# RWKV-style mixing and a top-2 expert layer on eight cores: weight pieces by single block, output tiles in a row, seven tiles summed on TensorE

**Profile.** The page is one execution under the profiler, slowest core; times in us unless marked ns, Lnnn a source line. Parts: engine busy times, 40 slices in busy tenths (PEclk is TensorE's granted clock), DMA queues, the critical chain, the costliest instruction groups (busy, mean ns, idle before and its releaser), DMA issues.

```text
span 509.8 us, 7402 instructions; the slowest of 8 cores (504.3 to 509.8 us)
## 1 busy us (share of the span) xinstructions
PE 410.0 (80%) x1994; PEld 179.3 (35%) x1994; DVE 249.1 (49%) x511; ACT 186.9 (37%) x276; POOL 121.2 (24%) x180
## 2 busy tenths in 40 slices
PE   0599889999899989989875099949999999930573
PEld 0144334444444444434432044414334444410110
DVE  1166764666566756677844013211332017578642
ACT  1022213444655455314634222213223235553353
POOL 8600070004300010307880000630000032224340
PEclk9999998999999999999997579979999999985565
DMA  7999999955999983283999947885544569976585
GB/s 129 191 172 170 160 161 169 191 108 142 233 236 222 239 169 103 49 139 145 183 254 239 156 98 166 224 214 141 125 125 125 151 154 229 318 234 239 173 249 194
DMA packets 76533, 90.71 MB, mean 178 GB/s; under 512 B 45640, under 2 KB 45640, under 8 KB 76496
## 3 DMA queue, kind: packets, MB, share of 16 engines
q0 software_dynamic: 21312, 46.18, 48.7%
q10 hardware_dynamic: 46832, 25.43, 20.0%
q1 hardware_dynamic: 8352, 18.63, 11.4%
HBM read 75.58 MB, written 33.82 MB: 215 GB/s over the span
## 4 chain that ended last, share of the span: by engine, by line
PE 63%; DMA 13%; DVE 8%; issue 5%; another core or an unknown queue 4%; POOL 3%; ACT 3%; ACTq 1%; DVEq 0%; POOLq 0%
PE pr L380 23%; PE psP L302 22%; PE psY L324 9%; DMA W<-xh 9%; POOL W L199 2%; DMA xsT<-xs_d 2%; DMA out<-z 2%; PE psT L337 1%; DVE bns L568 1%; DVE xr L536 1%; DVE bns L569 1%; DVE z L730 1%; DVE z L725 1%; PE pr L429 1%
## 5 line engine op out<-in xcount | busy, mean ns | idle before, releaser
L302 PE MATMUL psP<-W 128*128 128x512 bf16 x768 | 171.9, 382 | 19.2 <-DMA W<-wp 12.4
L380 PE MATMUL pr<-W,xsT 128*128 x624 | 142.4, 387 | 25.5 <-DMA xsT<-xs_d 16.5
L302 PEld LDWEIGHTS psP<-W 128*128 128x128 bf16 x768 | 74.5, 98 | 111.3 <-issue 24.3
L380 PEld LDWEIGHTS pr<-W,xsT 128*128 128x128 bf16 x624 | 60.8, 99 | 104.1 <-issue 38.5
L851 ACT CAST yb<-pr 128x1024 bf16<-128x1024 f32 x39 | 39.3, 1009 | 106.4 <-PE pr L380 91.5
L324 PE MATMUL psY<-wob,X 128*128 128x512 bf16 x208 | 48.7, 389 | 7.0 <-DVE xr L536 3.1
L203 POOL DMA_DIRECT2D W<-we x64 | 34.3, 605 | 77.4 <-PE psP L302 77.4
L239 POOL DMA_INDIRECT xs_d<-X,slot x32 | 32.2, 1005 | 76.4 <-DVE slot L532 68.3
L818 ACT ACTIVATE vb<-psP 128x512 bf16<-128x512 f32 x32 | 19.1, 596 | 78.6 <-PE psP L302 73.9
L278 POOL DMA_INDIRECT g1b<-ys_d,slot x16 | 15.3, 956 | 123.9 <-DMA ys_d<-yb 77.4
L536 DVE TENSOR_TENSOR kv<-psP,vb 128x512 f32<-128x512 f32 x32 | 22.1, 691 | 38.8 <-PE psP L302 37.8
(11 more groups left out here) (151 smaller groups left out, 345.4 us busy)
## 6 DMA issues: line engine op xcount, KB each, us to landing
W<-we POOLq DMA_DIRECT2D x64, 256.0 KB, 23.1
ys_d<-yb SPq DMA_DIRECT2D x39, 256.0 KB
xr<-xt SPq DMA_DIRECT2D x16, 512.0 KB, 8.8
out<-z ACTq DMA_DIRECT2D x16, 512.0 KB
xs_d<-X ACTq DMA_DIRECT2D x1, 6656.0 KB, 59.0
W<-wp POOLq DMA_DIRECT2D x24, 256.0 KB, 27.8
W<-xh POOLq DMA_DIRECT2D x16, 256.0 KB, 15.6
wob<-wo POOLq DMA_DIRECT2D x1, 2048.0 KB, 57.7
```

The lines of the kernel that those rows point to most:

```text
L302: ins = t.matmul(psP[n % 4][:, :], wcol(ec, kind, dc), xcol(c, dc), start=(dc == 0), stop=(dc == DC - 1))
L380: ins = t.matmul(ps[:, h * 512:(h + 1) * 512], xsT[j % 4][:, dc * 128:(dc + 1) * 128], W[dc][:, bass.ds(col + 512 if h else col, 512)], st ...
```

**Timings so far.**

| what | value |
|---|---|
| time, median of 3 (lowest to highest) | 519.32 us (514.9 to 524.63) |
| the profiled execution's own time | 511.43 us |
| its span on the core shown | 509.8 us |
| TensorE, VectorE, ScalarE busy | 410.0, 249.1, 186.9 us |
| chain that ended last, by engine | PE 63%, DMA 13%, DVE 8% |
| expert products (L380) | 142.4 us, x624 |
| attention products (L302) | 171.9 us, x768 |
| output products (L324) into psY | 48.7 us, x208 |

**Reference program.**

```python
k = x @ Wk.T; v = x @ Wv.T; r = sigmoid(x @ Wr.T)        # D = 1024
kv = k * v                                               # scan over the sequence:
wkv_t = state + exp(time_first) * kv_t
state = exp(-exp(time_decay)) * state + kv_t
x = layernorm(x + (r * wkv) @ Wo.T)
w = softmax(x @ W_router.T + b_router)                   # 8 experts, the two largest are kept
y = sum over e of w_e * (x @ W_experts[e].T + b_experts[e])
out = layernorm(x + y)
```

**Change tried.** Each expert weight block is loaded after the last product that reads the attention block lying under it, one wait for each of 24 blocks, ahead of most of the scatters. Output tiles 10 to 15 come in a row after the last unit. A third PSUM pair (`psY`) joins the two `pr` pairs in a ring for output tiles 10 to 15, expert tiles and totals. Tile 9 moves from VectorE's combine to TensorE's totals; tiles 10 to 15 get their own gather buffers and all seven their own result buffers, in the place of `W`, and SyncE stores them. Gates are computed after the second routing, `rank(1)` stands after expert tile 5 instead of 4, loads of xsT are issued ahead of the transposition copy of tile 14, and `yb` has two buffers instead of three. Earlier stages: the first token loads wait for unit 3, the zero fill of `xs_d` is issued during chunk 1, output tiles 8 and 9 are placed between the products of unit 0 of chunk 3, and the transposition copies of chunk 2 keep one step.

```diff
+TD = 9
+            zt = [osb(f"zt{i}", [128, 1024], F32, end) for i in range(TT - TD)]
+            gt = [[osb(f"gt{i}_{k}", [128, 1024], BF16, end) for k in range(2)] for i in range(TB)]
+        ring = [psY] + pr
...
+            def over_block(n):
+                g.wait_ge((pe_v, pe_k, pe_r)[n % 3], 24 + n // 3 + 1)
+                expert(4 + n // 8, (n % 8,))
             g.wait_ge(pe_r, 24)
             expert(7, range(4))
-            g.wait_ge(pe_k, 27)
-            expert(4)
+            for n in range(15):
+                over_block(n)
             g.wait_ge(d_zero, 16)
             g.wait_ge(slot_done, 1)
             g.wait_ge(x1_done, TA)
             scatter(range(0, 4), d_scA)
-            g.wait_ge(pe_v, 30)
-            expert(5)
-            scatter(range(4, 7), d_scA)
-            g.wait_ge(pe_k, 31)
-            expert(6, range(4))
-            scatter(range(7, TA), d_scA)
+            for n in range(15, 24):
+                over_block(n)
             g.wait_ge(pe_r, 32)
-            expert(6, range(4, 8))
             expert(7, range(4, 8))
+            scatter(range(4, TA), d_scA)
             g.wait_ge(slot_done, 2)
             g.wait_ge(x1_done, TT)
             scatter(range(TA, TT), d_scB)
...
+            for t in (0, 1, TD) + tuple(range(2, TD)):
+                if 2 <= t < TD:
                     g.wait_ge(z_done, t - 1)
+                gather(t, 0, g1b[g_of(t)], d_g1[g_of(t)])
+                gather(t, 1, g2b[g_of(t)], d_g2[g_of(t)])
+            for i in range(2):
+                g.wait_ge(d_ys[i], 16 * len(range(i, NT, 2)))
+            for t in range(TA, TT):
+                gather(t, 0, gt[t - TA][0], d_gt[t - TA])
+                gather(t, 1, gt[t - TA][1], d_gt[t - TA])
...
-            unit(2, 0)
-            ort(2)
-            otr(3)
-            unit(2, 1)
-            ort(3)
-            omm(4)
...
             ort(6)
+            unit(3, 0, (0,))
             omm(8)
+            otr(7)
+            unit(3, 0, (1,))
             omm(9)
-            unit(3, 0, (0,))
-            otr(7)
-            unit(3, 0, (1, 2))
+            unit(3, 0, (2,))
...
             unit(3, 3)
+            unit(3, 4, (0,))
             rank(0)
-            unit(3, 4)
-            omm(10)
-            unit(3, 5)
-            omm(11)
...
+            unit(3, 4, (1, 2))
+            for ec in range(5, DC):
+                unit(3, ec)
+            for i in range(10, 16):
+                omm(i)
+                if i >= 13:
+                    ort(i - 3)
+                if i >= 12:
+                    otr(i - 2)
             for j in range(NT):
+                if j < 3:
+                    ort(13 + j)
+                if j < 2:
+                    otr(14 + j)
                 fmm(j)
-                if j == 4:
+                if j == 5:
                     rank(1)
...
-            for i in range(TA, TT):
+            for i in range(TD, TT):
                 total(i)
...
                     top2(0)
-                if ec == 3:
+                if ec == 4:
                     slots(0)
-                if ec == 4:
-                    norm(10)
-                if ec == 5:
-                    norm(11)
-            for i in range(12, 16):
+            for i in range(10, 16):
                 norm(i)
-            gates(0)
             v.wait_ge(pe_rt, TT)
             top2(1)
             slots(1)
+            gates(0)
             gates(1)
...
-            for i in range(TA):
+            for i in range(TD):
                 combine(i)
+                if i == 3:
+                    for k in range(TD, TT):
+                        diagonals(k)
...
-                if j in (31, 32, 33, 35, 36, 37):
+                if j in (30, 31, 32, 34, 35, 36, 38):
                     final(nf)
...
+            sy.wait_ge(pe_r, 4)
```

More of the change, by code:

```diff
@@ L51, in sem @@
             return outer.enter_context(nc.semaphore(name))
+        with ExitStack() as end:
+            zt = [osb(f"zt{i}", [128, 1024], F32, end) for i in range(TT - TD)]
+            gt = [[osb(f"gt{i}_{k}", [128, 1024], BF16, end) for k in range(2)] for i in range(TB)]
         W = [osb(f"W{dc}", [128, NE * 1024], BF16) for dc in range(DC)]
@@ L76, in build_nc @@
         bns = osb("bns", [128, 24])
-        mv = osb("mv", [128, 4])
+        mv1, mv2 = osb("mv1", [128, 2 * TT]), osb("mv2", [128, 2 * TT])
         rs1 = osb("rs1", [128, TT])
@@ L123, in build_nc @@
         xsT = [osb(f"xsT{i}", [128, 1024], BF16) for i in range(4)]
-        yb = [osb(f"yb{i}", [128, 1024], BF16) for i in range(3)]
-        g1b = [osb(f"g1b{i}", [128, 1024], BF16) for i in range(2)]
-        g2b = [osb(f"g2b{i}", [128, 1024], BF16) for i in range(2)]
+        yb = [osb(f"yb{i}", [128, 1024], BF16) for i in range(2)]
+        g1b = [osb(f"g1b{i}", [128, 1024], BF16) for i in range(3)]
+        g2b = [osb(f"g2b{i}", [128, 1024], BF16) for i in range(3)]
         bexb = osb("bexb", [NE, D], BF16)
@@ L133, in build_nc @@
         psR = outer.enter_context(nc.psum_tensor("psR", [128, 512], F32))
+        psY = outer.enter_context(nc.psum_tensor("psY", [128, 1024], F32))
         with ExitStack() as q1:
             psT = q1.enter_context(nc.psum_tensor("psT", [128, 1024], BF16))
-            psY = q1.enter_context(nc.psum_tensor("psY", [128, 1024], F32))
-            psP = [q1.enter_context(nc.psum_tensor(f"psP{i}", [128, 512], F32)) for i in range(4)]
         psB = outer.enter_context(nc.psum_tensor("psB", [128, 512], F32))
-        outer.enter_context(nc.psum_tensor("above_psY", [128, 1024], F32))
+        with ExitStack() as q2:
+            psP = [q2.enter_context(nc.psum_tensor(f"psP{i}", [128, 512], F32)) for i in range(4)]
         pr = [outer.enter_context(nc.psum_tensor(f"pr{i}", [128, 1024], F32)) for i in range(2)]
+        ring = [psY] + pr
         d_small = sem("d_small")
@@ L152, in build_nc @@
         d_xs = [sem(f"d_xs{i}") for i in range(4)]
-        d_ys = [sem(f"d_ys{i}") for i in range(3)]
-        d_g1 = [sem(f"d_g1_{i}") for i in range(2)]
-        d_g2 = [sem(f"d_g2_{i}") for i in range(2)]
+        d_ys = [sem(f"d_ys{i}") for i in range(2)]
+        d_g1 = [sem(f"d_g1_{i}") for i in range(3)]
+        d_g2 = [sem(f"d_g2_{i}") for i in range(3)]
+        d_gt = [sem(f"d_gt{i}") for i in range(TB)]
         d_out = [sem(f"d_out{i}") for i in range(3)]
+        d_outt = sem("d_outt")
         zero_done = sem("zero_done")
@@ L184, in dcol_of @@
         def dcol_of(i, k):
-            o = (i - TA) * 1024 + k * 128
+            o = ((i - TD) * 2 + k) * 128
             return X1[:, o:o + 128]
@@ L264, in _, with gather, g_of @@
             g.dma_start(out=bexb[:], in_=bex[:, :]).then_inc(d_bex, 16)
[L266 to L275, removed]
-                    g.wait_ge(z_done, t - 1)
[L277 to L281, removed]
+            def gather(t, k, dst, s):
+                g.indirect_dma_start(
+                    out=dst[:], out_offset=None, in_=ys_d[0:(ATILES if t < TA else NT) * 128, :],
+                    in_offset=bass.IndirectOffsetOnAxis(ap=slot[:, k * TT + t:k * TT + t + 1], axis=0)
+                ).then_inc(s, 16)
+            def g_of(t):
+                return 2 if t == TD else t % 2
+            for i in range(2):
+                g.wait_ge(d_ys[i], 16 * len(range(i, ATILES, 2)))
+            for t in (0, 1, TD) + tuple(range(2, TD)):
+                if 2 <= t < TD:
+                    g.wait_ge(z_done, t - 1)
+                gather(t, 0, g1b[g_of(t)], d_g1[g_of(t)])
+                gather(t, 1, g2b[g_of(t)], d_g2[g_of(t)])
+            for i in range(2):
+                g.wait_ge(d_ys[i], 16 * len(range(i, NT, 2)))
+            for t in range(TA, TT):
+                gather(t, 0, gt[t - TA][0], d_gt[t - TA])
+                gather(t, 1, gt[t - TA][1], d_gt[t - TA])
         @block.tensor
@@ L308, in omm @@
                 c = i // 4
-                ps = psY if i < 13 else pr[(i - 13) % 2]
+                ps = psY if i < 10 else ring[(i - 10) % 3]
                 if i == 0:
                     t.wait_ge(d_wo, 16)
[L312 to L315, removed]
+                if i == 11:
                     t.wait_ge(v_ev, 32)
@@ L318, in omm @@
                     t.wait_ge(th_ev, 32)
-                else:
-                    t.wait_ge(y_done, 14)
+                if 1 <= i <= 10:
+                    t.wait_ge(y_done, i)
+                if i >= 13:
+                    t.wait_ge(y_done, i - 2)
                 for dc in range(DC):
@@ L372, in fmm @@
                 t.wait_ge(d_xs[j % 4], 16 * (j // 4 + 1))
-                if j < 2:
-                    t.wait_ge(y_done, 15 + j)
-                else:
-                    t.wait_ge(yb_ev, j - 1)
-                ps = pr[(j + 1) % 2]
+                if j < 3:
+                    t.wait_ge(y_done, 14 + j)
+                else:
+                    t.wait_ge(yb_ev, j - 2)
+                ps = ring[j % 3]
                 for dc in range(DC):
@@ L418, in total @@
```

(200 more changed lines are left out.)

28 lines of the change are left out of this document (13 added, 15 removed).

**Forecast.** Bounds were the hand-over to the expert stage, the wait for the second scatter, and the tail: 16 + 5 + 13 = 34 us, 519.3 to 485 us. Predicted 486 us, 8 times in 10 between 472 and 502.

**Outcome.** New time over old: 0.9652, so faster.

| | before | after |
|---|---|---|
| median of 6 runs | 516.17 us (514.9 to 524.63) | 500.67 us (495.85 to 516.43) |
| ratio to before, 95% interval | | 0.9652 (0.9598 to 0.9707) |

By the ratio the kernel is faster by 3.5%, about 18 us (the medians lie 15.5 us apart); 486 us and 34 us off were predicted.

A forecast was written before the change was run, and what follows sets the result against it.

The forecast's parts named there:

- The start: Hand-over to the expert stage, 252 to 294 us: single-block waits let weights start during attention units; 16 us off.
- shorter TensorE waits: Hand-over to the expert stage: output tiles 10-15 in three PSUM pairs shorten TensorE's own waits; within the 16 us.
- The second scatter's wait: TensorE stands 6.3 us behind an eviction; later gates and a third PSUM pair covering one more tile give 5 us.
- the later rank: Wait for the second scatter: rank comes one tile later, named against the gain without a size of its own.
- the rival for the rest: Three-buffer experiment: final normalisations, one tile earlier and seven, hold ScalarE; a third buffer returns at most 1 us; no chance given.
- The tail: From 440 us to the end: seven overlapping totals make 22 us for 34; 13 us off together with the combine.
- the one combine less: VectorE's combines, 440 to 476 us: one fewer is worth about 4 us, counted within the 13 us.
- The 3.7 us per total: Tail: TensorE's time for each of the four later totals, from 22.23/6 at clock 0.55.
- The way to a slower time: First expert tile 15 us later through scatters behind weights and six norms, little tail gain: about 531 us; slower 0.04.

The follow-up runs named there:

- the first four experiments: Changed kernel with GpSimd's old weight and scatter order (0.9867 of before), old tail waits (0.9777), rank products two tiles earlier (0.9535), or three eviction buffers (500.86 us).

**Why the prediction was right in direction and half in size.**

- **The outcome.** I forecast 34 us less and a time of 486 us; by the ratio of 0.9652 the kernel became 18 us faster, and its median is 500.67 us. Two causes make it up, both shown. The weight pieces that wait for single blocks use DMA time that lay idle: with GpSimd's old order of weights and scatters alone put back the first expert tile's eviction goes from 287.8 back to 302.1 us and the kernel to 0.9867 of before. And the tail's gathers and totals no longer wait for the combines and for one another: with those waits alone put back the last eviction to the end takes 50.5 us instead of 40.0, and the kernel stands at 0.9777 of before.
- **The start, said to give 16 us: right mechanism, 10.1 us measured.** The DMA share from 200 to 220 us rose from 0.40 to 0.95. The 16 us were read off one core's wait for its first load (16.5 us), as if nearly all of it could go; but the DMA engines are still full from 240 to 260 us (1.06), and on cores 0 to 2 the last scatters land 15.6 to 17.4 us after their issue. On core 3 the row of output tiles came last instead: the first load was issued at 276.57 us, right behind the normalisation of output tile 15. Putting the first group's scatters ahead of the late weights made the start 5 us later; the old order holds some of that too, so of the 14.3 us that it cost about 9 are the single-block waits, an estimate that takes the two to add up. I had named the DMA load as a bound and sized it too small. From 220 to 240 us the DMA share is still 0.46, while GpSimd waits 8.7 us for the routing's slots with later blocks queued behind that wait; loading those ahead of it wasn't tried.
- **The output tiles in a row.** I counted shorter TensorE waits among the start's causes. With the old weight order and the new attention order the start was no better than before (302.1 us against 297.9 on cores 0 to 3, 299.7 against 301.7 on cores 4 to 7), so they count only together with the weights.
- **The second scatter's wait, said to give 5 us: 0.8 us.** This step failed. I reckoned that gates moved out of the way and a third PSUM pair would shorten TensorE's stand near expert tile 10. The gates' wait did fall, from 22.4 to 4.4 us, but it was beside the chain. The second group's scatters follow the place of the rank products: on every core they start 20.8 us after the first eviction with the rank behind expert tile 4 (before), 24.5 us with it behind tile 5 (after) and 17.6 us with it behind tile 3. So the 3.7 us of the later rank, which I named and did not price, took back the one tile of 3.5 us that a third pair covers. An earlier rank gave little in this stretch either (the ratio of that run, 0.9535, leaves more open): with it two tiles earlier the stretch was still 46.9 us on cores 4 to 7 (48.4 us before), because the twelve scatters take 13.6 us to issue and the eviction behind them then came 7.2 to 13.5 us after the last issue instead of 4.3 to 5.0. I had also read the stand as one behind the load that needs these scatters. That holds on cores 4 to 7; on cores 0 to 3, whose rows I had read, ScalarE stands one or two tiles ahead of that load, 10.8 us before and 9.0 us after on core 3, and the profile names no DMA for it. Which transfer it is stays open.
- **The last expert tiles: not in my sum, 5.0 us lost.** I let a third PSUM pair speak for this stretch and passed over `yb`, the eviction buffers, going from three to two. After the change ScalarE's evictions wait 7 to 9 us for the store two tiles back on three of four cores (in part put down to a DMA that the profile does not name), and none before. With three buffers the stretch is 44.4 us instead of 47.9, so some 3.5 us of the 5.0 are theirs on cores 0 to 3. The final normalisations, which stand one tile earlier and are seven, are the rival for the rest: ScalarE stood 10.9 us ahead of them in this stretch before and 14.8 us after (means of cores 0 to 3), but they weren't altered alone. The end did not move with the third buffer: the time came back as a longer tail (43.8 us).
- **The tail, said to give 13 us with the combine: 11.5 us.** Right, and by the mechanism named, gathers issued in a row and totals at 3.9 us each in the place of waits in a circle; but the one combine less, priced at 4 us, gave little by itself: with the old waits back and that combine still gone the tail was 1.0 us shorter than before. TensorE's granted clock was 0.50, the lower of its two levels (1.2 GHz), from 450 to 491 us on core 3, where it was busy 23.48 us of 41. It had stood 5.1 us before 450.67 us and 9.8 us for the first gather, and from 463 to 480 us it was busy 16.97 of 17 us with the clock still at 0.50; a product with gathered rows took 0.63 us. The Trainium skill, "TensorE: Matmul & The Clock Gate", part 1, says that the engine falls back to half clock when it has been idle; the trace agrees with the fall. The 3.7 us per total that I took from before held this already, at a granted clock of 0.55.
- **What it adds up to.** Predicted 16 + 5 + 13 = 34; measured 10.1 + 0.8 + 0.5 - 5.0 + 11.5 = 17.9. The waits at the start and in the tail were there, but I valued each as if its removal met no other limit; the time falls into the range that I gave (472 to 502 us) near its upper end. The way to a slower time, scatters behind the weights and norms delaying the first tile by 15 us, did not come about; scatters ahead of the weights were the worse order.

**What to carry to other kernels.**

When a stretch is full of DMA traffic, look for an idle DMA stretch ahead of it and move work there by finer waits; the order inside the full stretch decides what lands last, which moved the start by 5 us here. At the end of a kernel, buffers of their own for the last gathers, in dead memory, turn a circle of waits into a queue. Count what a change takes away to make room: with a buffer fewer between evictions and their stores, ScalarE waited 6.2 us for stores in the last ten expert tiles (mean of cores 0 to 3), where it had not waited before.

**What was not expected of the hardware.**

- With the combined tiles stored at once by ScalarE, the evictions' stores, which SyncE sends, held ScalarE 11.4 us instead of 7.3 on core 3 (means of the two dies 9.3 and 13.6 us; 3.4 and 5.8 us on the same chip with the scatters first and the stores left alone). Whether those stores landed later, or the evictions only came to them earlier, was not read. The Trainium skill, "DMA: Bandwidth & Descriptors", section "Issuing engines are not separate DMA queues", says that transfers started by different engines run on the same 16 DMA engines and interleave; the waits fit that, but no run here isolates it.
- In the stretch from the 1st to the 13th eviction, the two dies differ in nearly every execution, and not always the same way: before, 52.8 us on cores 0 to 3 and 48.4 us on cores 4 to 7; with stores at once, 48.2 and 52.2 us. The two profiled executions in which the dies change places (stores at once, scatters first) were on another chip than the first four experiments. On the die with the longer stretch the eviction that stands comes a tile or two earlier, ahead of the load that needs the second scatter. The cause wasn't tried, but comparisons of this stretch have to be made between dies that read alike.
